# The second phase's weights are unpacked beside the first phase's rows, and the phases interleave

### Which function is being tuned?

```python
x = layernorm(x + retention(x))        # mish(x @ wg.T) * groupnorm(heads) @ wo.T
x = layernorm(x + cross_attention(x, memory, mask))
w_up   = ((q_up   - 7.5) * repeat(scale_up, 64)).T    # [512, 2048]
w_down = ((q_down - 7.5) * repeat(scale_down, 64)).T  # [2048, 512]
hid = relu(x @ w_up + b_up + x @ a_up @ b_up_lora)
x = layernorm(x + hid @ w_down + b_down + hid @ a_down @ b_down_lora)
```

### Which lines change?

One function with one memory map, whose addresses are fixed by hand, replaces the two phases. The eight groups of weights (four of up, four of down, four 128x512 pieces each) are unpacked one per step: group b+1 in step b, from b = -1 to 6. A group loads its two small matrices (la, lb) and its pieces into x_raw, where the next row's x stood before; the finished pieces are stored to the scratch tensor ws, and only then is the next x loaded. The rank-16 products ("L") take turns in the two PSUM banks that the gate (G), values (V) and head statistics (ST) use. The up weights come back from ws in the last of these steps, the down weights in the last row; they are split into high and low parts by ScalarE and GpSimd, in place, in the last retention row and beside the first feed-forward row. The last retention row and the first attention row are interleaved.

```diff
-PASS_BOTH = [("ST", 0), ("ST", 1), ("ST", 2), ("G", 0), ("V", 0), ("ST", 3), ("G", 1), ("V", 1), ("G", 2), ("V", 2),
-             ("G", 3), ("V", 3)]
+PASS_BOTH = [("L", 0), ("ST", 0), ("L", 1), ("ST", 1), ("L", 2), ("ST", 2), ("G", 0), ("V", 0), ("L", 3), ("ST", 3),
+             ("G", 1), ("V", 1), ("G", 2), ("V", 2), ("G", 3), ("V", 3)]
...
+THEN_BOTH = [("G", 0), ("V", 0), ("L", 3), ("ST", 3), ("T", 0), ("T", 1), ("G", 1), ("T", 2), ("V", 1), ("T", 3),
+             ("G", 2), ("T", 4), ("V", 2), ("T", 5), ("G", 3), ("T", 6), ("V", 3), ("T", 7)]
...
         @block.sync
...
+            def store_piece(g, n):
+                sp.wait_ge(w_done, 4 * g + n + 1)
+                sp.dma_start(ws[g, :, n, :], q_slot(n)).then_inc(ws_out[n % 2], 16)
...
+            def group(g):
+                sp.dma_start(x_raw[0:LK, 2, :], la[g]).then_inc(lora_in, 16)
+                sp.dma_start(x_raw[0:LK, 3, :], lb[g]).then_inc(lora_in, 16)
+                load_piece(g, 0)
+                sp.wait_ge(st_hi, 2 * (g + 1))
+                sp.wait_ge(st_lo, 2 * (g + 1))
+                load_piece(g, 1)
+                for n in range(2):
+                    store_piece(g, n)
+                    stored(g, n)
+                    load_piece(g, n + 2)
+                for n in range(2, 4):
+                    store_piece(g, n)
+                for n in range(2, 4):
+                    stored(g, n)
...
+            def store_x1(b):
+                sp.wait_ge(x1_done, b + 1)
+                sp.dma_start(x1s[b].rearrange("(c p) n -> p c n", p=P), x_tok[:, :, :]).then_inc(x1_out, 16)
+                sp.wait_ge(x1_out, 16 * (b + 1))
...
+            for b in range(-1, B - 1):
...
+                    sp.wait_ge(xs_hi, NK * (b + 1))
+                    sp.wait_ge(xs_lo, NK * (b + 1))
+                group(b + 1)
+                if b + 2 < B:
                     sp.dma_start(x_raw[:, :, :], xT[b + 2].rearrange("(k p) t -> p k t", p=P)).then_inc(x_in, 16)
...
+                if b >= 0:
+                    store_x1(b)
                     sp.dma_start(x_tok[:, :, :], x[b + 1].rearrange("(c p) n -> p c n", p=P)).then_inc(xtok_in, 16)
...
         @block.tensor
...
+            def pass_bank(b, what, n):
+
+                i = PASSES.index((b, what, n))
+                if i >= 2:
+                    before, kind, m = PASSES[i - 2]
+                    if kind == "L":
+                        pe.wait_ge(w_done, 4 * (before + 1) + m + 1)
+                    else:
+                        pe.wait_ge(pas_read, pass_reads(i - 2))
+                return pas[i % 2]
...
+            def lora(g, n, bank):
+
+                if n == 0:
+                    pe.wait_ge(st_hi, 2 * (g + 1))
+                    pe.wait_ge(st_lo, 2 * (g + 1))
+                nc.tensor.matmul(bank[:, :], st_a[0:LK, n * P:(n + 1) * P], st_b[0:LK, :],
+                                 start=True, stop=True).then_inc(lora_done, 1)
...
+                    if b >= 0:
+                        if p:
+                            stage(b, "L", p - 1)
+                            stage(b, "ST", p - 1)
                         retention(b, p)
...
+            b = B - 1
+            retention(b, 0)
+            transpose_x1(0, 0)
+            transpose_x1(0, 1)
+            scores(b, 1)
+            stage(b, "ST", 0)
+            retention(b, 1)
...
+            memory_scores(0)
+            scores(b, 3)
+            stage(b, "ST", 2)
+            retention(b, 3)
+            stage(b, "ST", 3)
+            transpose_probs(0)
+            for c in range(NC):
+                read_memory(0, c)
+            for c in range(NC):
+                project_out(b, c)
+            for k in range(NK):
+                transpose_x2(0, k)
+            up(0, 0)
...
         @block.scalar
...
+            for b in range(-1, B - 1):
+                if b >= 0:
+                    round_lora(b + 1)
+                for p in range(NP - 1):
+                    stage(b, "ST" if b >= 0 else "G", p)
...
         @block.vector
...
+            def scale_weights(g, n):
+
+                dve.wait_ge(q_in[n % 2], 48 * (2 * g + n // 2 + 1))
+                nc.vector.scalar_tensor_tensor(q_slot(n), q_slot(n).bitcast(I32), -7.5, s_slot(n),
+                                               ALU.add, ALU.mult).then_inc(deq_done, 1)
+
+            def add_lora(g, n):
+                dve.wait_ge(deq_done, 4 * g + n + 1)
+                dve.wait_ge(lora_done, 4 * g + n + 1)
+                bank = pas[PASSES.index((g - 1, "L", n)) % 2]
+                nc.vector.tensor_tensor(q_slot(n), q_slot(n), bank[:, :], ALU.add).then_inc(w_done, 1)
...
+            for b in range(-1, B - 1):
+                g = b + 1
+                for p in range(NP):
+                    if b >= 0 and p:
+                        mask_scores(b, 2 * p)
+                        mask_scores(b, 2 * p + 1)
+                        scale_weights(g, p - 1)
+                        pair_variance(b, p - 1)
+                    rotate(b + 1, p)
...
+                        if p:
+                            pair_affine(b, p - 1)
+                            add_lora(g, p - 1)
+                        pair_moments(b, p)
+                        if p:
+                            gated(b, p - 1)
...
+                    scale_weights(g, 3)
+                    pair_variance(b, NP - 1)
+                    pair_affine(b, NP - 1)
+                    add_lora(g, 3)
+                    gated(b, NP - 1)
...
         @block.gpsimd
...
+            for b in range(-1, B - 1):
+                if b >= 0:
+                    lora_lo(b + 1)
+                for p in range(NP):
+                    if b >= 0 and p:
+                        rstd(b, p - 1)
+                    rotate(b + 1, p)
```

More of the change, by code:

```diff
@@ L100, in stacked, with __init__ @@
     return out
[L103 to L107, removed]
 class Links:
-    def __init__(self, eng, sem, base):
-        self.eng, self.sem, self.base, self.n = eng, sem, base, 0
+    def __init__(self, eng, sem):
+        self.eng, self.sem, self.n = eng, sem, 0
     def __call__(self, ins):
@@ L138 @@
[L138 to L156, removed]
@@ L159 @@
[L159 to L248, removed]
@@ L296, in retention_phase @@
         pret = [pb(f"pret{i}", [P, 512]) for i in range(2)]
+        pxa = [acc[:, n, :] for n in range(2)]
+        pup = [t[:, :] for t in pas]
+        pdn = [t[:, :, :].rearrange("p c q -> p (c q)") for t in psc] + [t[:, :] for t in pret]
         wx_in = [sem(f"wx_in{k}") for k in range(NK)]
@@ new lines, in _ @@
+            for b in range(-1, B - 1):
+                if b < 0:
+                    sp.dma_start(x_tok[:, :, :], x[0].rearrange("(c p) n -> p c n", p=P)).then_inc(xtok_in, 16)
+                    sp.wait_ge(first_hi, NK)
+                    sp.wait_ge(first_xlo, NK)
+                else:
[3 more added lines that the diff above has]
+                if b + 2 < B:
+                    sp.dma_start(x_raw[:, :, :], xT[b + 2].rearrange("(k p) t -> p k t", p=P)).then_inc(x_in, 16)
+                else:
+                    for g in range(4):
+                        if g == 0:
+                            sp.wait_ge(qk_done, NC * B)
+                        if g == 2:
+                            sp.wait_ge(v_done, NC * B)
+                            sp.wait_ge(g_done, NP * B)
+                        sp.dma_start(w1_f[:, :, up_cols(g)], ws[g]).then_inc(up_in[g], 16)
@@ new lines, in _ @@
+            sp.dma_start(bdn_s[:, :], bdn.to_broadcast([P, D])).then_inc(bdn_in, 16)
+            store_x1(B - 1)
+            for b in range(B):
+                if b + 1 < B:
+                    sp.wait_ge(rd_done, NC * (b + 1))
+                    load_ctx(b + 1)
+                    sp.wait_ge(x2b_done, b + 1)
+                    load_x1(b + 1)
+                for c in range(NC):
+                    sp.wait_ge(z_done, NC * b + c + 1)
+                    sp.dma_start(out[b, c * P:(c + 1) * P, :], z_slot(b, c)).then_inc(z_free[c % 2], 16)
@@ L383, in _ @@
+            for z in z_free:
+                sp.wait_ge(z, 16 * (B * NC // 2))
         @block.tensor
@@ L390, in project_qk @@
             def project_qk(b, c):
-                first = isinstance(b, int) and b == 0 and c == 0
-                if c == 0:
-                    if not (isinstance(b, int) and b == 0):
-                        pe.wait_ge(s_read, (NC - 1) * b)
-                else:
+                if c:
                     pe.wait_ge(qk_read, NC * b + c)
+                elif b:
+                    pe.wait_ge(s_read, (NC - 1) * b)
                 ts = slice(c * P, (c + 1) * P)
@@ L399, in project_qk @@
                 for n, k in order if c else sorted(order, key=lambda x: x[1]):
-                    if first and n == 0:
+                    if c == 0 and n == 0 and b == 0:
                         pe.wait_ge(first_hi, k + 1)
@@ new lines, in transpose_x1 @@
+            def transpose_x1(b, k):
+                if k == 0:
```

(385 more changed lines are left out.)

989 lines of the change are left out of this document (325 added, 664 removed).

### What did one profiled run look like?

How to read it: one execution, slowest core, us unless ns; L and a number is a source line. 1 busy time by engine, 2 the same in 40 slices (tenths; PEclk the granted TensorE clock), 3 DMA queues, 4 the chain that set the end, 5 groups by cost and what they waited for, 6 DMA issues and landing times.

```text
span 1482.6 us, 17921 instructions
## 1 busy us (share of the span) xinstructions
PE 1410.9 (95%) x7360; PEld 1169.4 (79%) x7360; DVE 688.8 (46%) x1446; ACT 348.4 (23%) x590; POOL 236.1 (16%) x196
## 2 busy tenths in 40 slices
PE   6999999999999999565999999999999999999997
PEld 5888888888888887443888888888888888888885
DVE  4374747474747473968334324243253342432413
ACT  4212121212121212223322222222222222222321
POOL 4130303030303031426300101001010010010200
PEclk9999999999999999665999999999999999999998
DMA  6000202020202021747000202002010020020000
GB/s 240 20 9 1 86 0 86 1 86 1 86 1 86 1 80 45 211 105 198 34 0 1 68 1 68 0 1 68 1 40 29 1 68 1 1 68 1 29 1 29
DMA packets 40690, 68.71 MB, mean 46 GB/s; under 512 B 9184, under 2 KB 9312, under 8 KB 40448
## 3 DMA queue, kind: packets, MB, share of 16 engines
q1 hardware_dynamic: 40608, 67.56, 14.4%
HBM read 51.82 MB, written 15.73 MB: 46 GB/s over the span
## 4 chain that ended last, share of the span: by engine, by line
PE 47%; issue 5%; DVE 2%; DMA 1%; POOL 0%; SPq 0%; ACT 0%; POOLq 0%; DVEq 0%
PE pup L985 7%; PE pup L983 7%; PE pup L984 7%; PE pdn L983 7%; PE pdn L985 7%; PE pdn L984 7%; PE pxa L1004 2%; PE pxa L1033 1%; PE pxa L996 1%; DVE w_new L232 1%; PE pxa L1023 0%; PE pxa L1024 0%; DMA mask_s<-in_mask 0%; POOL x2b L1318 0%; DVE x_tok L1244 0%
## 5 line engine op out<-in xcount | busy, mean ns | idle before, releaser
L1157 DVE TENSOR_TENSOR hid_l<-hid,hid_h 128x512 fp32r<-128x512 f32 x128 | 94.3, 737 | 437.3 <-ACT hid_h L1116 437.3
L1115 ACT ACTIVATE hid<-pup,bup_s 128x512 f32<-128x512 f32 x128 | 88.2, 689 | 514.1 <-PE pup L985 514.1
L983 PE MATMUL pdn<-wd_h,hid_h 128*128 128x512 f32 x512 | 204.1, 399 | 0.0
L985 PE MATMUL pup<-x_l,w_h 128*128 128x512 f32 x512 | 200.2, 391 | 0.0
L983 PE MATMUL pup<-x_h,w_h 128*128 128x512 f32 x512 | 200.2, 391 | 0.0
L984 PE MATMUL pup<-x_h,w_l 128*128 128x512 f32 x512 | 199.9, 390 | 0.0
L985 PE MATMUL pdn<-wd_l,hid_h 128*128 128x512 f32 x512 | 199.9, 390 | 0.0
L984 PE MATMUL pdn<-wd_h,hid_l 128*128 128x512 f32 x512 | 199.4, 389 | 0.0
L386 PE MATMUL acc<-w_h,x_h 128*128 128x512 f32 x256 | 105.1, 411 | 13.1 <-POOL x_l L827 10.0
L985 PEld LDWEIGHTS pdn<-wd_l,hid_h 128*128 128x128 f32 x512 | 96.1, 188 | 20.9
L983 PEld LDWEIGHTS pup<-x_h,w_h 128*128 128x128 f32 x512 | 96.7, 189 | 20.1
(11 more groups left out here) (154 smaller groups left out, 2316.3 us busy)
## 6 DMA issues: line engine op xcount, KB each, us to landing
x_tok<-in_x SPq DMA_DIRECT2D x8, 1024.0 KB, 5.6
out<-z_out SPq DMA_DIRECT2D x30, 256.0 KB, 2.1
x_raw<-in_xT SPq DMA_DIRECT2D x7, 1024.0 KB, 8.0
x_scratch<-x_tok SPq DMA_DIRECT2D x7, 1024.0 KB, 4.3
x_tok<-x_scratch SPq DMA_DIRECT2D x7, 1024.0 KB, 5.5
x_raw<-in_qup SPq DMA_DIRECT2D x16, 256.0 KB, 4.3
qk_tok<-in_sup SPq DMA_DIRECT2D x32, 128.0 KB, 4.5
x2b<-in_qdn SPq DMA_DIRECT2D x16, 256.0 KB, 4.9
```

The source lines that it names most:

```text
L983: nc.tensor.matmul(dst, lh, rh, start=first, stop=False)
L985: return nc.tensor.matmul(dst, lh, rl, start=False, stop=last)
L1115: nc.scalar.activation(hid[:, f % 2, :], pup[f % 2][:, :], ACT.Relu, bias=bup_s[:, f:f + 1])
L1157: return nc.vector.tensor_tensor(dst, a, hi.bitcast(F32), ALU.subtract)
```

### How fast was the old version?

| what | value |
|---|---|
| median of 3 runs | 1483.41 us |
| the profiled execution's own time | 1484.35 us |
| its span | 1482.6 us |
| TensorE busy | 1410.9 us (95%) |
| VectorE busy | 688.8 us (46%) |
| ScalarE busy | 348.4 us (23%) |
| GpSimd busy | 236.1 us (16%) |

### Did it help?

New time over old: 1.0431, so slower.

The kernel takes 1547.23 us (median; 1543.79 to 1549.35) against 1483.47 us before: a ratio of 1.0431, with a 95% interval of 1.0414 to 1.0449. It is slower by 64 us. The spans of the two profiled executions are 1547.5 and 1482.6 us, 64.9 us apart.

The account below looks back on a forecast made before the run. The prediction took TensorE to bound both phases, with only the boundary between them open. Its terms summed as 1483 - 58 + 50 + 45 + 6 = 1526, shaded to 1522 us, range 1486 to 1556.

Parts of the forecast that it names:

- The two waits that it named: In the rows, TensorE waits for late small matrices (7.5 us a row) and for additions before gate products (3.1, about 2 us).
- The time between the phases falls from 118.7 to about 60 us, a gain of 58.: From last row's scores to first up product: weights and first attention row move out, leaving VectorE's four head pairs, 60 us.
- The first gate product waits 3.1 us for the third addition, the second about 2 us for the fourth.: In seven unpacking rows, gate products wait for VectorE's additions behind affine steps; with small terms, about 50 us.
- The small matrices come late in six rows, 7.5 us each.: Requested after the preceding row's store, ready near 238 us, first correction product due at 231.4; 45 us in six rows.
- The rows lose about 101 us in all.: Before the last row's scores: seven rows lose about 50 us, late small matrices 45, first row's loading some 6.
- Small products, a further wait and fuller VectorE rounds cost 2 us a row, the first row's loading 6 us.: In unpacking rows, four small products, a wait for values' eviction and fuller VectorE rounds: 2 us; first row's loading: 6.
- The sum, 1526, was shaded down to 1522.: Whole kernel: the terms summed to 1526 us, and the stated forecast was lowered to 1522 us.
- The rival reading: In the rows, from the experiments: unpacking's VectorE work and transfers do not fit; time above 1500 us with both moves.

### Why was the prediction right?

The forecast was slower, 1522 us within 1486 to 1556; the kernel took 1547.23 us, 25 us above the forecast. The two waits that it named are the ones that the trace shows. That the time lies inside the range is in part luck: the sum left out what the lower clock costs, and terms that were too high made up for some of it.

The main cause is order, not work. The rows of the first phase grew from 74.1 to 92.9 us because TensorE stopped at two places in each and ran at half speed for some microseconds behind the stops: it stopped at a group's first rank-16 product, whose small matrices were requested only after the finished row's store had landed (42.2 us in six rows), and at the first two gate products, whose PSUM bank (the buffer that TensorE writes a product to) was freed by an addition that VectorE made behind the pair's affine step (32.0 us in seven rows). With the requests moved ahead of the store alone the kernel took 1494.4 us, with the addition moved ahead of the pair's variance alone 1499.1 us, with both 1450.0 us, faster than the kernel before; with the unpacking left out, not moved elsewhere, it took 1426.7 us.

Point by point:

- *The time between the phases falls from 118.7 to about 60 us, a gain of 58.* Right: 62.9 us, a gain of 55.8. Its four head pairs follow each other 8.4 to 8.9 us apart, where some 8 were forecast. With no unpacking beside the rows the same stretch took 61.5 us, so the unpacking hardly touches it from where it now stands. How the gain splits between taking the unpacking out and interleaving the two rows wasn't tried apart.
- *The first gate product waits 3.1 us for the third addition, the second about 2 us for the fourth.* Right in place and nearly in size: 2.99 and 1.59 us in the row that was read, 32.0 us in seven rows, where 36 were counted.
- *The small matrices come late in six rows, 7.5 us each.* Right: 42.2 us in six rows, 7.0 each, where 45 were counted. They were requested at 349.4 us of a row whose store had been issued at 344.6; the second one held ScalarE until 356.0, 6.1 us after its request. When it was requested ahead of x_tok it took 2.7 us, so standing behind that transfer cost about 3.4 us of the wait. The Trainium skill ("DMA: Bandwidth & Descriptors", Queues, rings and completion order) says that each DMA engine takes the descriptors of a queue in their order; these two times agree.
- *The rows lose about 101 us in all.* Too little, and this is the term that was mis-sized: the stretch before the last row's scores grew by 122.8 us. What was left out is the clock. Every wait counted as idle time alone, but behind most of them TensorE's granted clock fell to its lower level of 1.2 GHz for some microseconds before it rose to 2.4 GHz again. In one row the three stretches behind the waits are 6.0 us at 0.55, 3.6 at 0.53 and 3.4 at 0.58: 0.45 x 6.0 + 0.47 x 3.6 + 0.42 x 3.4 = 5.8 us lost on top of 11.9 us of idle time (6.88 + 2.99 + 0.46 + 1.59). With some 1.3 us for the four small products (TensorE was busy for 75.48 us of a row with both moves, for 74.15 without unpacking) that makes 19.0 us; the row took 93.3 us, 19.1 more than before. By the trace's clock record TensorE was busy at the lower level for 60 us of the six rows, so some 30 us were lost there, more than the missing 22: the waits had been counted at 81 us in all and measured 74.2, and the small terms were too high as well. The runs with one move each say the same: taking away 42.2 us of idle time gave 52.8 us, and 32.0 gave 48.2.
- *Small products, a further wait and fuller VectorE rounds cost 2 us a row, the first row's loading 6 us.* About right: the products took 1.3 us a row, and up to the first row's store, which holds the first row's loading and one unpacking row, 11.8 us were lost (160.83 against 148.99), and 13 were forecast.
- *The sum, 1526, was shaded down to 1522.* That moved it away from the result.

The Trainium skill ("TensorE: Matmul & The Clock Gate", Part 1) says that back-to-back matmuls of 512 columns start 426.7 ns apart at the lower clock and 215.7 ns apart at the full one. The trace agrees at the lower clock and is a little above at the full one: the gate products after the wait of 2.99 us start 0.43 us apart from 386.15 to 388.71 us and 0.23 us apart from 389.42 us on.

The rival reading, that VectorE or the transfers had no room beside the rows, fell as the main cause: with both moves VectorE was busy for 49.8 us of a row of 77.6 us, with the same work and the same transfers. About 3.3 us a row (77.4 against 74.1) are left of it. In the row that was read 1.3 us of these are the small products, and TensorE idled for 2.1 us, 1.7 of them before query and key projections that waited for VectorE's rotation: that much the fuller VectorE does cost.

### What carries over to other kernels?

Work hidden beside a busy engine costs little only if nothing that the engine waits for sits late in another engine's program. When a shared buffer gets a new user, look for what frees it and how far down its engine's program that stands, and when a request is added to a queue, look at the wait ahead of it: here two moves of a few lines, with the same work, were worth 97 us and turned a loss of 4.3% into a gain of 2.3%. Price a wait on TensorE at its length and the stretch at the lower clock that can follow it.

### What did the runs show of the hardware that was not expected?

- The same wait was not always followed by the lower clock. TensorE idled for 1.59 us before the second gate product in each of seven rows: over the next 3.4 us the granted clock was 0.54 to 0.58 in three of them and 1.00 in four. With the early requests alone, a wait of 2.99 us in one row was followed by 3.4 us at 1.00.
- In the wait of 2.99 us of the row that was read the granted clock was still 1.00; it was low once the products ran again.
- In a row the waits for the bank (2.99 and 1.59 us, 4.6 together) cost 6.9 us when taken from the kernel's time (48.2 us over seven rows), half as much again as their length.
- The kernel with the early requests alone spread more than the others: 1487.84 to 1508.2 us in ten runs, where the kernel with both moves stayed within 5.2 us in four. Its times go with the clock: the mean granted clock was 0.986 in the shortest run and 0.972 in the longest, and 1.4% of 1500 us would be 21 us, where the two lie 20.4 us apart. Why the clock fell less often in some runs is open.
